# The last group's output products, the layer norm, the second ffn and the store as one pipeline by tiles

### What does this kernel compute?

```python
x = L0_attn_a_x                                  # 4 x 256 tokens, 512 features, f32
x = x + _L0_attn_a_ref(_layernorm(x), ...)
x = x + _L0_ffn_ref(_layernorm(x), ...)
x = x + _L0_attn_b_ref(_layernorm(x), ...)       # state-space block; ends in bsi,oi->bso with out_proj_w
x = x + _L0_ffn_ref(_layernorm(x), ...)          # x @ W.T + bias + lora, LoRA folded into one 512x512 weight

def _layernorm(x, axis=-1, eps=1e-05):
    m = jnp.mean(x, axis=axis, keepdims=True)
    v = jnp.var(x, axis=axis, keepdims=True)
    return (x - m) / jnp.sqrt(v + eps)
```

### What does the change do?

In the last group, `tail` is made to run the layer norm, the second ffn and the store as well. In step t TensorE makes the output products of tile t, then the transposes of tile t-1, then the ffn products of tile t-2; VectorE, ScalarE and GpSimd follow the same order. The statistics are taken and inverted for one tile at a time. The ffn weights are loaded into the buffers of the input weights, and each tile of x is stored by a DMA of its own. The stage "ffn2" and the single store are gone.

```diff
-            state_space(nc, m, d, c)
-        with ExitStack() as c:
-            weff = [sb(f"weff_again_{p}", [P, DC, D], F16, c=c) for p in "hl"]
-            token_stage(nc, m, "ffn2", c, weights=weff, bias=m.bias, weights_from=weff_kept)
-
-        stored = m.sem("stored")
-        with nc.Block() as block:
-            @block.sync
-            def _(sp):
-                sp.dma_start(out.rearrange("b s d -> (b s) d").rearrange("(t p) d -> p t d", p=P),
-                             m.x[:, :, :]).then_inc(stored, 16)
-                sp.wait_ge(stored, 16)
+            state_space(nc, m, d, c, out.rearrange("b s d -> (b s) d").rearrange("(t p) d -> p t d", p=P))
...
+    (stats_done, moments_done, ln_sd_done, ln_rstd_done, _, normed, turned, hi_done, lo_done, product, added,
+     biased) = m.stage_sems
+    was = m.stage_counts
+    stored = sem("stored")
+    weff = [raw[p][:, :, :].rearrange("p a d -> p (a d)").bitcast(F16).rearrange("p (c d) -> p c d", c=DC)
+            for p in range(2)]
+    ln_stats, ln_moments, ln_rstd = sb("ln_stats", [P, TT, 6]), sb("ln_moments", [P, TT, 2]), sb("ln_rstd", [P, TT])
+    ln_tile, ln_parts = conv, w_p
+    b_turn, b_ffn = (b_w, b_l), b_proj
...
+            sp.wait_ge(w_lo, GROUPS * 18 + CREDIT)
+            for p in range(2):
+                sp.dma_start(weff[p], m.weff_kept[p]).then_inc(m.weff_moved, 16)
+            for t in range(TT):
+                sp.wait_ge(added, was[added] + t + 1)
+                sp.dma_start(out[:, t, :], m.x[:, t, :]).then_inc(stored, 16)
+            sp.wait_ge(stored, 16 * TT)
...
-                for t in range(TT):
+                if not more:
+                    pe.wait_ge(m.weff_moved, 64)
+                for t in range(TT + (0 if more else 2)):
+                    if t >= TT:
+                        last_layer(t)
+                        continue
                     pe.wait_ge(out_added, g * TT + t - 1 + CREDIT)
                     pe.wait_ge(out_lo, g * TT + t + 1)
                     passes = [ab for j in range(GP) for ab in split_passes(
@@ -1289,6 +1301,31 @@
                     for i, (x, w) in enumerate(passes):
                         last = nc.tensor.matmul(b_out[t % 2][:, :], x, w, start=i == 0, stop=i == len(passes) - 1)
                     last.then_inc(out_ready, 1)
+                    if not more:
+                        last_layer(t)
+
+            def last_layer(i):
+                if 0 <= i - 1 < TT:
+                    t = i - 1
+                    pe.wait_ge(normed, was[normed] + t + 1)
+                    if t >= 2:
+                        pe.wait_ge(lo_done, was[lo_done] + t - 1)
+                    for c_ in range(DC):
+                        last = nc.tensor.transpose(b_turn[t % 2][:, c_ * P:(c_ + 1) * P],
+                                                   ln_tile[t % 2][:, c_ * P:(c_ + 1) * P], m.ident[:, :])
+                    last.then_inc(turned, 1)
+                if 0 <= i - 2 < TT:
+                    ffn(i - 2)
+
+            def ffn(t):
+                pe.wait_ge(lo_done, was[lo_done] + t + 1)
+                if t >= 2:
+                    pe.wait_ge(added, was[added] + t - 1)
+                passes = [ab for c_ in range(DC) for ab in split_passes(
+                    ln_parts[t % 2][0][:, c_, :], ln_parts[t % 2][1][:, c_, :], weff[0][:, c_, :], weff[1][:, c_, :])]
+                for i, (x, w) in enumerate(passes):
+                    last = nc.tensor.matmul(b_ffn[t % 2][:, :], x, w, start=i == 0, stop=i == len(passes) - 1)
+                last.then_inc(product, 1)
 
             groups(pe, prologue, step, tail)
...
                     if t == 1 and more:
                         decays((g + 1) * GP, 0)
+                    if not more:
+                        last_layer(t)
+                if not more:
+                    last_layer(TT)
+                    last_layer(TT + 1)
+
+            def last_layer(i):
+                if 0 <= i - 1 < TT:
+                    t = i - 1
+                    act.wait_ge(moments_done, was[moments_done] + t + 1)
+                    nc.scalar.activation(ln_rstd[:, t:t + 1], ln_moments[:, t, 1:2], ACT.Sqrt, bias=m.eps[:, 0:1]
+                                         ).then_inc(ln_sd_done, 1)
+                if 0 <= i - 2 < TT:
+                    t = i - 2
+                    act.wait_ge(turned, was[turned] + t + 1)
+                    if t >= 2:
+                        act.wait_ge(product, was[product] + t - 1)
+                    nc.scalar.activation(ln_parts[t % 2][0][:, :, :].rearrange("p c q -> p (c q)"),
+                                         b_turn[t % 2][:, :], ACT.Copy, scale=XS).then_inc(hi_done, 1)
 
             groups(act, prologue, step, tail)
...
                                                    ALU.mult, ALU.add).then_inc(out_added, 1)
+                    if not more:
+                        last_layer(g, t)
+                if not more:
+                    last_layer(g, TT)
+                    last_layer(g, TT + 1)
+
+            def last_layer(g, i):
+                if i < TT:
+                    dve.wait_ge(out_added, g * TT + i + 1 + CREDIT)
+                    nc.vector.bn_stats(ln_stats[:, i, :], m.x[:, i, :]).then_inc(stats_done, 1)
+                    dve.wait_ge(stats_done, was[stats_done] + i + 1)
+                    nc.vector.bn_aggr(ln_moments[:, i, :], ln_stats[:, i, :]).then_inc(moments_done, 1)
+                if 0 <= i - 2 < TT:
+                    t = i - 2
+                    dve.wait_ge(hi_done, was[hi_done] + t + 1)
+                    nc.vector.scalar_tensor_tensor(
+                        ln_parts[t % 2][1][:, :, :].rearrange("p c q -> p (c q)"), b_turn[t % 2][:, :], XS,
+                        ln_parts[t % 2][0][:, :, :].rearrange("p c q -> p (c q)"), ALU.mult, ALU.subtract
+                    ).then_inc(lo_done, 1)
+                if 0 <= i - 1 < TT:
+                    t = i - 1
+                    dve.wait_ge(ln_sd_done, was[ln_sd_done] + t + 1)
+                    nc.vector.reciprocal(ln_rstd[:, t:t + 1], ln_rstd[:, t:t + 1]).then_inc(ln_rstd_done, 1)
+                    dve.wait_ge(ln_rstd_done, was[ln_rstd_done] + t + 1)
+                    if t >= 2:
+                        dve.wait_ge(turned, was[turned] + t - 1)
+                    nc.vector.tensor_scalar(ln_tile[t % 2][:, :], m.x[:, t, :], ln_moments[:, t, 0:1],
+                                            ln_rstd[:, t:t + 1], ALU.subtract, ALU.mult).then_inc(normed, 1)
+                if 0 <= i - 3 < TT:
+                    add_ffn(i - 3)
+                if i == TT + 1:
+                    add_ffn(TT - 1)
+
+            def add_ffn(t):
+                dve.wait_ge(product, was[product] + t + 1)
+                dve.wait_ge(biased, was[biased] + t + 1)
+                nc.vector.scalar_tensor_tensor(m.x[:, t, :], b_ffn[t % 2][:, :], OUT_S, m.x[:, t, :],
+                                               ALU.mult, ALU.add).then_inc(added, 1)
...
                 gate_and_square(g, GP - 1, 1, 1)
+                if not more:
+                    for t in range(TT):
+                        pool.wait_ge(normed, was[normed] + t + 1)
+                        nc.gpsimd.tensor_tensor(m.x[:, t, :], m.x[:, t, :], m.bias[:, :], ALU.add
+                                                ).then_inc(biased, 1)
```

More of the change, by code:

```diff
@@ L72, in build @@
         m.bank = [ctx.enter_context(nc.psum_tensor(f"bank{i}", [P, 512], F32)) for i in range(8)]
-        weff_kept = nc.dram_tensor("weff_kept", [2, P, DC, D], F16, kind="Internal").ap()
+        m.weff_kept = nc.dram_tensor("weff_kept", [2, P, DC, D], F16, kind="Internal").ap()
         m.weff_moved = m.sem("weff_moved")
@@ L82, in build @@
             with ExitStack() as c:
-                token_stage(nc, m, "ffn1", c, weights=weff, bias=m.bias, weights_to=weff_kept)
+                token_stage(nc, m, "ffn1", c, weights=weff, bias=m.bias, weights_to=m.weff_kept)
         with ExitStack() as c:
-            state_space(nc, m, d, c)
-        with ExitStack() as c:
-            weff = [sb(f"weff_again_{p}", [P, DC, D], F16, c=c) for p in "hl"]
-            token_stage(nc, m, "ffn2", c, weights=weff, bias=m.bias, weights_from=weff_kept)
-        stored = m.sem("stored")
-        with nc.Block() as block:
-            @block.sync
-            def _(sp):
-                sp.dma_start(out.rearrange("b s d -> (b s) d").rearrange("(t p) d -> p t d", p=P),
-                             m.x[:, :, :]).then_inc(stored, 16)
-                sp.wait_ge(stored, 16)
+            state_space(nc, m, d, c, out.rearrange("b s d -> (b s) d").rearrange("(t p) d -> p t d", p=P))
 def setup(nc, m, d, weff_p):
@@ L936, in _, with state_space @@
                     last.then_inc(wo_done, 1)
-def state_space(nc, m, d, c):
+def state_space(nc, m, d, c, out):
     def sb(n, shape, dt=F32):
```

### What does the profiler show before the change?

How to read it: one execution, slowest core, us unless ns; L and a number is a source line. 1 busy time by engine, 2 the same in 40 slices (tenths; PEclk the granted TensorE clock), 3 DMA queues, 4 the chain that set the end, 5 groups by cost and what they waited for, 6 DMA issues and landing times. The chain is left out here.

```text
span 2808.0 us, 51611 instructions
## 1 busy us (share of the span) xinstructions
PE 2508.4 (89%) x15612; PEld 1321.9 (47%) x15612; DVE 1759.2 (63%) x2401; ACT 1416.4 (50%) x2068; POOL 988.3 (35%) x888
## 2 busy tenths in 40 slices
PE   6799999999999682799998999999999999999967
PEld 3344444444444231455555555554554555554543
DVE  4355555555555343687687686786785885876854
ACT  3355555555555302575465464574573763764631
POOL 1000000000000010186384483582781871862851
PEclk8899999999999895899999999999999999999988
DMA  3433433343334203233132132131231330331301
GB/s 107 141 90 90 98 94 90 89 98 93 91 89 98 87 15 23 88 130 109 34 120 93 62 118 67 64 126 57 94 116 38 115 123 13 120 123 34 113 19 45
DMA packets 205071, 239.63 MB, mean 85 GB/s; under 512 B 64512, under 2 KB 132608, under 8 KB 196800
## 3 DMA queue, kind: packets, MB, share of 16 engines
q1 hardware_dynamic: 204992, 238.77, 29.6%
HBM read 174.73 MB, written 12.85 MB: 67 GB/s over the span
## 5 line engine op out<-in xcount | busy, mean ns | idle before, releaser
L806 ACT ACTIVATE probs<-bank 128x512 f32<-128x512 f32 x512 | 304.8, 597 | 410.7 <-PE bank L731 406.0
L1143 PE MATMUL bank<-xT_hi,w_in_h 128*128 128x512 f16 x1152 | 437.7, 380 | 47.5 <-DVE conv L1447 47.5
L1447 DVE SCALAR_TENSOR_TENSOR conv<-bank,chan,conv 128x510 f32<-128x510 f32 (+2 forms) x480 | 351.9, 745 | 169.3 <-ACT conv L1309 140.7
L1143 PE MATMUL bank<-xT_lo,w_in_h 128*128 128x512 f16 x1152 | 437.1, 379 | 0.0
L1143 PE MATMUL bank<-xT_hi,w_in_l 128*128 128x512 f16 x1152 | 437.0, 379 | 0.0
L850 DVE TENSOR_REDUCE neg_max<-bank 128x2 f32<-128x512 f32 x512 | 324.2, 685 | 94.7 <-PE bank L712 94.3
L1619 POOL TENSOR_TENSOR g_t<-acum_slot,cb_diag 128x512 f32<-128x512 f32 x256 | 320.7, 1274 | 73.6 <-ACT acum_slot L1335 70.1
L677 POOL COPY vals_slot<-vals 128x80 f32 (+1 forms) x64 | 16.3, 256 | 848.8 <-PE bank L742 848.8
L1630 POOL TENSOR_TENSOR gated<-y,gate 128x512 f32 (+1 forms) x128 | 198.0, 1547 | 71.6 <-DVE y L1492 71.6
L842 DVE SCALAR_TENSOR_TENSOR q_l<-bank,q_h 128x512 f16<-128x512 f32 x128 | 87.9, 687 | 200.7 <-ACT q_h L785 200.7
L1290 PE MATMUL bank<-wout_h,gated_h 128*128 128x512 f16 x512 | 194.7, 380 | 21.2 <-DVE gated_l L1592 21.2
(11 more groups left out here) (213 smaller groups left out, 4432.6 us busy)
## 6 DMA issues: line engine op xcount, KB each, us to landing
acum_slot<-acum_rows SPq DMA_DIRECT2D x64, 1024.0 KB, 4.8
in_raw<-_L_attn_b_in_proj_w_dram SPq DMA_DIRECT2D x128, 256.0 KB, 4.5
rope_raw<-in_L_attn_a_Wq_rope_dram SPq DMA_DIRECT2D x64, 256.0 KB, 2.8
q_b<-q_h SPq DMA_DIRECT2D x128, 128.0 KB, 2.3
q_a<-q_h SPq DMA_DIRECT2D x128, 128.0 KB, 2.3
q_a<-q_l SPq DMA_DIRECT2D x128, 128.0 KB, 2.4
out_raw<-L_attn_b_out_proj_w_dram SPq DMA_DIRECT2D x64, 256.0 KB, 4.8
grow_slot<-grow_rows SPq DMA_DIRECT2D x128, 128.0 KB, 5.0
```

The lines of the kernel that those rows point to most:

```text
L806: nc.scalar.activation(probs[u][:, :, :].rearrange("p e q -> p (e q)"), st_bank[u % 2][:, :], ACT.Exp, scale=EXP_SCALE).then_inc(exp_done, 1)
L1143: last = nc.tensor.matmul(b_proj[h][:, :], x, w, start=i == 0, stop=i == len(passes) - 1)
L1447: nc.vector.scalar_tensor_tensor(acc[:, :, back:], src[:, :, 0:256 - back], chan[:, ds(t0, 1), 3 - back], acc[:, :, back:], ALU.mult, ALU. ...
```

### How fast was the old version?

| what | value |
|---|---|
| device time, median of 3 | 2809.89 us (2808.78 to 2810.94) |
| profiled execution, device time | 2809.74 us |
| profiled execution, span | 2808.0 us |
| TensorE busy, share of the span | 89% |
| first output product of the last group starts | 2720.31 us |
| last addition of these products to x starts | 2763.64 us |
| DMA of the ffn weights issued | 2764.61 us |
| first ffn product starts (in the chain of waits) | 2773.44 us |
| its 12 products, at half clock | 5.30 us |
| reciprocal of the deviations of two tiles, VectorE | 0.17 us |
| aggregation of one tile's statistics, VectorE, mean | 0.156 us |
| last addition of the ffn starts | 2799.55 us |
| store of x, 2048 KB, issue to landing | 7.1 us |

### What did the forecast say?

TensorE was taken to bound the last 90 us: 11.2 us cycles with a 3.0 us wait lead to 2812 us, plus 4 us of slow clock a span of 2816, plus 1.7 us; predicted 2818 us, range 2811 to 2828.

### Faster or slower?

Change in run time: +0.48%.

The kernel became slower: 2822.32 us (median of 6 runs, 2821.92 to 2825.58) against 2809.42 us (median of 6 runs), a ratio of 1.0048 with a 95% interval of 1.0036 to 1.0061. Four runs of the kernel after took about 2822 us, at a mean granted clock of 0.962 to 0.963, and two about 2825 us, at 0.961; the profiled execution is one of these two (2824.99 us, span 2823.2 us), so its span overstates the median run by some 2.7 us.

The account below looks back on a forecast made before the run.

Parts of the forecast that it names:

- a wait in every step: Last 90 us, TensorE's in-order queue: behind tile t's products it waits for tile t-1's normalisation; a cycle of 11.2 us, before 8.2.
- The length of the wait: Six VectorE instructions from adding tile t to normalising tile t-1, with hand-overs: about 3.0 us in every tile.
- the clock term: TensorE behind the bubbles: two or three of seven followed by the lower clock, 1.2 instead of 2.4 GHz, 4 us.
- The waiting before the first ffn product: Seam between the two stages, last output product to first ffn product: 9.8 us removed, with 2.7 us of slow clock behind it.
- The store: End of the program: most of the single 2 MB store's 7.1 us goes, against an estimated 2.6 us for one tile's share.
- A small term left out: TensorE's transposes of each tile in the ffn: counted at 0.44 us, with nothing added for following a wait.
- The forecast other side: VectorE's chain overlaps more than counted, bubbles are 1.5 us and the span ends near 2802 us; chance of faster 0.06.

### Why was the prediction right in its direction and its mechanism, and low in one term?

**The main cause, as forecast: a wait in every step that TensorE's order of instructions creates.** The prediction said that TensorE, behind the products of tile t, stands still until VectorE has added that product, taken its statistics and only then normalised tile t-1. The trace after shows seven such waits, 20.1 us in total, where the kernel before had 8.7 us in two. With the identical instructions, but the transposes and ffn products moved one step back in TensorE's queue, and ScalarE's high parts with them, the kernel took 2794.43 us, 0.9948 (0.9932 to 0.9965) of before, where the change took 2822.32 us, 1.0048 of before. So the fusion itself is worth about 15 us, and the order in which it was written turned that into a loss of 13 us. A third kernel divides the 27.9 us between the two orders: with the waits kept as they were and TensorE fed spare matmuls in them, it took 2814.11 us. So, by the medians, 8.2 us are slow clock behind the waits, and 19.7 us are the waits themselves with the slower transposes behind them.

**The length of the wait was right.** 3.0 us were forecast from the durations of six VectorE instructions; 2.94 us were measured in six of the steps and 2.34 us in the first, which has no low part to make.

**The mis-sized term was the clock.** The prediction put 4 us on it, for two or three of the seven waits followed by the lower clock. It was six of seven in the profiled execution. What that cost is read against full-clock durations: two sets of transposes 1.11 instead of 0.66 us (0.9), output products 6.40 instead of 5.19 (1.2), ffn products 3.69 instead of 2.59 (1.1) and four times about 4.28 instead of 2.59 (6.7), together 9.95 us. Against the forecast span of 2816 us the profiled one was 2823.2 us, and this term is 6 of the 7.2 us between them; transposes that were slower also at the full clock (1.5 us, below) and a longer slow start of the first two tiles (0.9 us) are the rest, less some 1.2 us of smaller terms. The median run took 2.7 us less than the profiled one and has no trace, so how many of its waits were followed by a fall stays open. With TensorE kept busy by nine spare matmuls in each wait, and the waits as long as ever, the kernel took 2814.11 us, 8.2 us less, and the granted clock was 1.00 from 2726 us, 4.5 us into the first output products, to the last product. The forecast without the clock term was a span of 2812 us; the span measured there was 2813.8 us, and its first output product began 1.2 us later than in the kernel before.

The prediction had taken its count of falls from idle stretches of 3.7 us, as before the output products at 2720. What was not expected is that waits of 2.3 to 2.9 us, each after more than 4 us of dense matmuls at the full clock, are nearly as effective. That one example was also weak evidence for a wait that follows fast work: before the change the clock had been at 0.50 from 2701 to 2717 us too, ahead of that idle stretch. Why the wait of step 5, as long as the others, had no fall behind it is not shown.

The Trainium skill, "TensorE: Matmul & The Clock Gate", section "HAM oscillation — how this bites in real kernels", describes a kernel in which the engine waits for a DMA in each tile, falls back, and begins each tile at the slower clock. The trace agrees as to the fall in six of seven steps, although the waits here, 2.34 and 2.94 us, are shorter than the 3 to 5 us of that kernel; as to the beginning it agrees in steps 1 and 2 only.

**The waiting before the first ffn product was counted rightly as a gain.** TensorE in the kernel before stood idle for 3.7 and 5.0 us between the two stages and made the first 12 ffn products in 5.30 instead of 2.59 us. That seam is gone. But seven short waits (20.1 us, and 9.95 us of slow clock) cost more than one long seam (8.7 us and 2.7 us).

**The store was right.** The forecast put 2.6 us, an estimate for which it gave no row, on one tile's store in place of 7.1 us. From the end of the last addition to the end of the span it was 7.8 us before and 2.4 us after (3.1 us from the start of the addition, less its own 0.7 us), and 2.0 us from issue to landing. The store by tiles put alone into the kernel before took 2804.63 us, 4.8 us less. The Trainium skill, "DMA: Bandwidth & Descriptors", section "Anatomy of one DMA — SWDGE (gpsimd) path", gives a fixed part of about 2.0 us for each DMA issued from GpSimd, beside a part that grows with the bytes. The stores here are issued from SyncE. The trace shows 2.0 us from issue to landing in all for 256 KB and 7.1 us for 2048 KB; a line through the two has a fixed part of 1.3 us (2.0 - 256 x 5.1 / 1792). That is an estimate from two sizes, lower than the page's figure for that other path.

**A small term left out:** transposes that follow a wait take 0.66 us at the full clock, in a continuous stretch 0.44 us, as the forecast had them. Seven times 0.22 us is 1.5 us.

**The forecast other side did not come.** A span near 2802 us needed waits of 1.5 us, by VectorE's instructions overlapping more. The statistics wait for the addition, the aggregate for the statistics, and the low part, the reciprocal and the normalisation stand in VectorE's queue behind them. Making the low part ahead of the addition might take its 0.6 us out of each wait; it was not tried.

### What carries over to other kernels?

When stages are fused into one loop over tiles, write down for each engine what the next instruction in its queue waits for, and count how much of the other engines' work lies between that and the engine's own last product. An engine that hands over and takes back within one step waits every time; move the take-back one step later, behind products that are independent of it (here 28 us for a shift of one step). On TensorE, price such a wait at more than its length, because the matmuls behind it may run at half the clock (here 8.2 us on top of 19.7 us).

### What did the runs show of the hardware that was not expected?

Idle stretches of TensorE of 2.34 and 2.94 us, with over 4 us of full-clock matmuls before them, were followed by the lower clock in six of seven cases, for some 3.3 us of matmuls each (9.95 us lost in all, half of the time at the lower clock). With TensorE idle for at most 1.0 us in each of the same places (6.5 us in seven waits), the clock did not fall once; no idle stretch between 1.0 and 2.3 us was tried. The fall can come late: in step 3 TensorE resumed at 2758.9 us with the clock still at 1.00 and lost it in the slice that begins at 2759; in the step after, it resumed at 2771.96 and ran its transposes at the full clock before the ffn products took 4.28 us. So in four of the six cases the wait ahead of a slow stretch is followed first by instructions that still run fast; in steps 1 and 2 the transposes were slow already (1.11 us).
